# Layer 2 of a four-layer network: convolutions over row pairs, and coarse filters made in groups of row pairs

### Which function is being tuned?

```python
def conv(x, w, b):                       # 3x3, 'SAME', 64 -> 64 channels
    return lax.conv_general_dilated(x, w, (1, 1), 'SAME', ...) + b
def resblock(x, w1, b1, w2, b2):
    return conv(leaky_relu(conv(x, w1, b1), 0.1), w2, b2) + x
y = avgpool(x, 4)                        # 32 x 32
y = block(y, blk1...)                    # 3 resblocks = 6 convolutions
y = maxpool(y, 2)                        # 16 x 16
y = block(y, blk2...)                    # 6 convolutions more
wt = conv(y, tok_w, tok_b)               # 1x1: 576 coarse filters per pixel
wt = image.resize(wt, bilinear)          # to 128 x 128
out = sum over 9 taps of xp[tap] * wt[tap]
# xp: x padded at the edges
```

### What does the change do?

The twelve convolutions now take the two rows of a pair (a row and the next one) as the 128 input rows of the weight, and give two output rows: 3 columns of taps x 2 blocks of row pairs, 6 matmuls instead of 9 (`pairs2`, made on the host). Activations lie twice, once shifted by one row, so no edge rows are exchanged. The six large convolutions are cut in two pieces of rows, and the cut moves up a row from one convolution to the next. The bias and leaky ReLU of the hidden results are one ScalarE function (`Prelu`), the residual adds are on VectorE, each in two operations, one for each half of the partitions. The first four weights are loaded at the end of layer 1 into the space of layer 1's PROD (`PRE`). The coarse filters are made in 5 groups, of 4 row pairs (128 partitions) each but the last, in staging tiles HI, MID and LOW, and 30 transfers place them in WT. Two of the bulk loads of layer 3's weights are issued after the sixth tile of the output.

The lines taken out stand in the kernel above (the per-tap loops, the copies of `fill`, the memsets of WTS and WT, `halves` and `stack`); here are the lines that take their place, with some unchanged ones between:

```diff
         lines = sb("lines", [128, 3])
         V = sb("V", [128, 3, 3])
                 sp.dma_start(t[:], k[name]).then_inc(const_loaded, 16)
 
         def halo(copy, t):
 
...
+CUTS = (11, 10, 9, 8, 7, 6)
+NPRE = 4
+FQ = 5
...
         SC16 = sb("SC16", [128, 1])
+        WPF = WP[:, 0:(12 - NPRE) * 12, :].rearrange("p n c -> p (n c)").rearrange("p (w x b c) -> p w x b c", w=12 - NPRE, x=3, b=2)
...
         def _(sp):
+            for w in range(12 - NPRE):
+                sp.dma_start(WPF[:, w], k["pairs2"][:, w + NPRE]).then_inc(weights_loaded[w], 16)
             for t, src in tables:
                 sp.dma_start(t, src).then_inc(tables_loaded, 16)
             sp.wait_ge(tables_loaded, 16 * len(tables))
...
+            act.dma_start(bias[:], k["bias2"]).then_inc(const_loaded, 16)
+            def scatter(odd):
+                ins = nc.scalar.activation(YP[UP_ if odd else LO, R2 + odd:R2 + odd + R2, 1:1 + S1], BS[UP_, odd:R1:2, :], ACT.Identity,
+                                           bias=norm[UP_, 1:2], scale=SC16[UP_, 0:1])
+                ins.then_inc(filled, 1)
+            act.wait_ge(scale_ready, 1)
+            scatter(0)
+            scatter(1)
+            def hidden(n, w, a, b, cols):
+                act.wait_ge(conv_done, n + 1)
+                d, ps = starts(w), psum(n, a, b, cols)
+                nc.scalar.activation(d[LO, a:b, 1:1 + cols], ps[LO], ACT.Prelu, bias=bias[LO, w:w + 1], alpha=0.1).then_inc(hid_ready, 1)
+                nc.scalar.activation(d[UP_, a + 1:b + 1, 1:1 + cols], ps[UP_], ACT.Prelu, bias=bias[UP_, w:w + 1], alpha=0.1
+                                     ).then_inc(hid_ready, 1)
+            for w, i, a, b in large:
+                if w % 2 == 0:
+                    hidden(2 * w + i, w, a, b, S1)
+            for w, n, a, b in small:
+                if w % 2 == 0:
+                    hidden(n, w, a, b, S2)
...
+            def conv(n, w, a, b, cols):
+                for t in range(6):
+                    x, blk = t // 2, t % 2
+                    mm = nc.tensor.matmul(psum(n, a, b, cols), weight(w, x, blk), ends(w)[:, a + blk:b + blk, x:x + cols],
+                                          start=t == 0, stop=t == 5)
                 mm.then_inc(conv_done, 1)
+            for w, i, a, b in large:
+                if i == 0:
+                    if w == 0:
+                        pe.wait_ge(pre_loaded, 16 * NPRE)
+                    elif w >= NPRE:
+                        pe.wait_ge(weights_loaded[w - NPRE], 16)
+                if w == 0:
+                    if i == 0:
+                        pe.wait_ge(sides_cleared, 4)
+                        pe.wait_ge(lines_cleared, 4)
+                        pe.wait_ge(filled, 4)
+                elif w % 2:
+                    pe.wait_ge(hid_ready, 2 * w + 2 * i)
+                else:
+                    pe.wait_ge(res_ready, 2 * (w - 1) + 2 * i)
+                conv(2 * w + i, w, a, b, S1)
+            for w, n, a, b in small:
+                pe.wait_ge(weights_loaded[w - NPRE], 16)
+                if w == 6:
+                    pe.wait_ge(pooled_ready, 2)
+                elif w % 2:
+                    pe.wait_ge(hid_ready, 12 + w - 5)
+                else:
+                    pe.wait_ge(res_ready, 12 + w - 6)
+                conv(n, w, a, b, S2)
...
+            for t in (YP, HP, YQ, HQ):
+                nc.gpsimd.memset(t[:, :, 0:t.shape[2]:t.shape[2] - 1], 0.0).then_inc(sides_cleared, 1)
+            pool.wait_ge(sides_cleared, 4)
+            nc.gpsimd.memset(YE[C:C + 1, :, :, :], 1.0).then_inc(image_cleared, 1)
...
+            def fill(odd):
+                v.tensor_scalar(YP[UP_ if odd else LO, odd:odd + R2, 1:1 + S1], BS[LO, odd:R1:2, :], SC16[LO, 0:1], norm[LO, 1:2],
+                                ALU.mult, ALU.add).then_inc(filled, 1)
+            def residual(n, w, a, b, cols):
+                dve.wait_ge(conv_done, n + 1)
+                d, ps = starts(w), psum(n, a, b, cols)
+                for part, at in ((LO, a), (UP_, a + 1)):
+                    e = d[part, at:at + b - a, 1:1 + cols]
+                    v.scalar_tensor_tensor(e, ps[part], bias[part, w:w + 1], e, ALU.add, ALU.add).then_inc(res_ready, 1)
...
+            fill(0)
+            fill(1)
...
+                if w % 2:
+                    residual(2 * w + i, w, a, b, S1)
+            dve.wait_ge(res_ready, 12)
+            dve.wait_ge(sides_cleared, 4)
+            v.tensor_tensor(MX[:, 0], YP[LO, 0:R1, 1:1 + S1:2], YP[LO, 0:R1, 2:1 + S1:2], ALU.max).then_inc(widest, 1)
+            v.tensor_tensor(MX[:, 1], YP[UP_, 1:1 + R1, 1:1 + S1:2], YP[UP_, 1:1 + R1, 2:1 + S1:2], ALU.max).then_inc(widest, 1)
+            dve.wait_ge(widest, 2)
+            v.tensor_tensor(YQ[LO, 0:R2, 1:1 + S2], MX[:, 0, 0:R1:2], MX[:, 1, 0:R1:2], ALU.max).then_inc(pooled_ready, 1)
+            v.tensor_tensor(YQ[UP_, 1:1 + R2, 1:1 + S2], MX[:, 0, 1:R1:2], MX[:, 1, 1:R1:2], ALU.max).then_inc(pooled_ready, 1)
+            for w, n, a, b in small[:-1]:
+                if w % 2:
+                    residual(n, w, a, b, S2)
                 if w == 9:
...
+            w, n, _, _ = small[-1]
+            dve.wait_ge(conv_done, n + 1)
+            ps = psum(n, 0, R2, S2)
+            for part, at, first, edge in ((LO, 0, 1, 0), (UP_, 1, 2, R2 - 1)):
+                old = YQ[part, at:at + R2, 1:1 + S2]
+                for d in range(2):
+                    v.scalar_tensor_tensor(YE[0:C, first:first + 2 * R2 - 1:2, d, :], ps[part], bias[part, w:w + 1], old, ALU.add, ALU.add)
+                shape = [C, 2, S2]
+                v.scalar_tensor_tensor(YE[0:C, (S2 + 1) * at, :, :], bc(ps[part, edge:edge + 1], shape), bias[part, w:w + 1],
+                                       bc(old[:, edge:edge + 1], shape), ALU.add, ALU.add
+                                       ).then_inc(edges_ready, 1)
...
+        NF2 = TAPS * C
+        HOLD = WP[:, CHP:3 * CHP, :].rearrange("p n c -> p (n c)")
+        HI, MID, LOW = (HOLD[:, 3 * NF2 * n:3 * NF2 * (n + 1)].bitcast(BF16).rearrange("p (s t h c) -> p s t h c", s=3, t=TAPS, h=2)
+                        for n in range(3))
+        REST = HOLD[:, 9 * NF2:11 * NF2].rearrange("p (n f) -> p n f", n=2)
...
+        def filters(i, u):
             n0, n1 = CUT[u]
+            rows = 128 if QORDER[i] < FQ - 1 else 32
+            return P[0:rows, (2 * i + u) % 8, 0:(n1 - n0) * C]
+        def span(i, u):
+            n0, n1 = CUT[u] if u is not None else (0, TAPS)
+            return 128 if QORDER[i] < FQ - 1 else 32, n0, n1
+        def held(t, i, u=None):
+            rows, n0, n1 = span(i, u)
+            slot, h = ((0, 0), (1, 0), (0, 1), (1, 1), (2, 1))[QORDER[i]]
+            return t[0:rows, slot, n0:n1, h, :]
+        def rest(i, u=None):
+            rows, n0, n1 = span(i, u)
+            return REST[0:rows, i % 2, n0 * C:n1 * C].rearrange("p (t c) -> p t c", t=n1 - n0)
+        def fresh(i, u):
+            return filters(i, u).rearrange("p (t c) -> p t c", c=C)
+        def place(issuer, part, m, h=None):
+            t = (HI, MID, LOW)[part]
+            ins, src = WT[32 * part:32 * part + 32, m], t[32 * (m % 4):32 * (m % 4) + 32, m // 4]
+            if m < S2 // 2:
+                issuer.dma_start(ins, src).then_inc(placed[m], 16)
+            else:
+                issuer.dma_start(ins[:, :, h, :], t[0:32, 2 * h, :, 1, :]).then_inc(placed[m], 16)
...
+            for part, ready in enumerate((hi_ready, mid_ready, low_ready)):
+                sp.wait_ge(ready, 2)
+                place(sp, part, 0)
+            for m in range(1, S2 // 2 + 1):
+                if m == 4:
+                    for t, src in ahead[:-2]:
+                        sp.dma_start(t, src).then_inc(ahead_loaded, 16)
+                    sp.wait_ge(low_ready, 4)
+                if m == 8:
+                    sp.wait_ge(low_ready, 5)
+                for part in range(3):
+                    for h in range(2 if m == S2 // 2 else 1):
+                        place(sp, part, m, h)
...
             for n in range(NT):
+                if n == 6:
+                    for m in range(S2 // 2 + 1):
+                        sp.wait_ge(placed[m], 96 if m == S2 // 2 else 48)
+                    for t, src in ahead[-2:]:
+                        sp.dma_start(t, src).then_inc(ahead_loaded, 16)
...
+            def high(i):
+                act.wait_ge(wt_done, i + 1)
+                for u in range(2):
+                    ins = nc.scalar.activation(held(HI, i, u), fresh(i, u), ACT.Copy)
                 ins.then_inc(hi_ready, 1)
+            def middle(i):
+                act.wait_ge(rest_ready, i + 1)
+                nc.scalar.activation(held(MID, i), rest(i), ACT.Copy).then_inc(mid_ready, 1)
+            high(0)
+            for i in range(FQ):
+                if i + 1 < FQ:
+                    high(i + 1)
+                middle(i)
...
+            for i in range(FQ):
+                if i == 4:
```

(118 more changed lines are left out.)

99 lines of the change are left out of this document (13 added, 86 removed).

### Where does the old version spend its time?

One profiled execution on the slowest core, in us unless ns is written; L12 is line 12 of the kernel. 1 busy time (PEld: TensorE's weight loads), 2 busy tenths in 40 slices (PEclk: granted clock), 3 DMA queues, 4 the chain that ended last, 5 costly groups with the idle time before them and its releaser, 6 DMA issues. The chain is left out here.

```text
span 1070.4 us, 12960 instructions; the slowest of 8 cores (1059.3 to 1070.4 us)
## 1 busy us (share of the span) xinstructions
PE 900.4 (84%) x4698; PEld 689.6 (64%) x4698; DVE 727.3 (68%) x1043; ACT 357.6 (33%) x542; POOL 370.7 (35%) x258
## 2 busy tenths in 40 slices
PE   0567898999676999999999994886599986989995
PEld 0455698999635888877887882335144435979992
DVE  3799969877248488889987435113999982997006
ACT  3378749574075241222111110001801112761000
POOL 0000000000000006767777506200877862983005
PEclk9989999899877999999999997899999996895558
DMA  8000000000341000000000008300601113000005
GB/s 174 0 1 1 1 1 2 1 1 1 89 99 42 1 1 1 1 1 1 0 1 1 2 1 111 45 1 23 229 21 43 44 44 109 1 1 2 1 1 158
DMA packets 41872, 33.50 MB, mean 31 GB/s; under 512 B 22257, under 2 KB 39889, under 8 KB 40178
## 3 DMA queue, kind: packets, MB, share of 16 engines
q1 hardware_dynamic: 40034, 32.20, 12.8%
q10 hardware_dynamic: 1776, 0.47, 0.3%
HBM read 24.27 MB, written 4.19 MB: 27 GB/s over the span
## 5 line engine op out<-in xcount | busy, mean ns | idle before, releaser
L1056 POOL TENSOR_TENSOR lines<-lines,b_PROD 128x1024 f32<-128x1024 f32 x64 | 156.7, 2448 | 123.6 <-DVE b_PROD L1157 117.2
L221 DVE TENSOR_TENSOR a_D<-a_iota,a_COORD 128x1024 f32<-128x1024 f32 x96 | 116.4, 1214 | 20.6 <-PE a_P L389 20.6
L314 ACT ACTIVATE a_D<-a_D 128x1024 f32<-128x1024 f32 x96 | 105.5, 1099 | 52.4 <-DVE a_D L221 52.2
L389 PE MATMUL a_P<-a_D 128*128 128x128 f32 x768 | 100.1, 283 | 25.1 <-DVE a_D L539 22.3
L389 PEld LDWEIGHTS a_P<-a_D 128*128 128x128 f32 x768 | 92.6, 194 | 39.7 <-DVE a_D L539 33.5
L1050 POOL MEMSET lines<- 128x1152 f32 x2 | 2.1, 1058 | 323.4 <-POOLq L58 323.4
L1157 DVE SCALAR_TENSOR_TENSOR b_PROD<-b_P,b_b3m,b_Y 128x1024 f32<-128x1024 f32 x64 | 81.8, 1281 | 29.3 <-PE b_P L1034 29.1
L940 PE MATMUL b_P<-b_G,b_W0P 128*128 128x512 f32 x288 | 92.9, 410 | 6.4 <-ACT b_W0P L845 6.4
L1652 DVE TENSOR_TENSOR WP<-d_P,g_G 128x512 f32<-128x512 f32 x144 | 90.7, 683 | 4.5 <-PE d_P L1576 3.7
L406 PE MATMUL a_P<-lines,a_XT 128*128 128x128 f32 x768 | 89.2, 280 | 4.5 <-ACT lines L320 3.1
L406 PEld LDWEIGHTS a_P<-lines,a_XT 128*128 128x128 f32 x768 | 88.7, 197 | 5.6 <-issue 5.6
(11 more groups left out here) (320 smaller groups left out, 1527.9 us busy)
## 6 DMA issues: line engine op xcount, KB each, us to landing
WP<-in_w_pairs_dram SPq DMA_DIRECT2D x4, 2080.0 KB, 13.8
a_D<-in_x_dram SPq DMA_DIRECT2D x8, 512.0 KB, 12.4
lines<-in_x_dram SPq DMA_DIRECT2D x8, 512.0 KB, 13.8
lines<-lines SPq DMA_DIRECT2D x128, 32.0 KB, 3.3
out_dram<-lines SPq DMA_DIRECT2D x4, 1024.0 KB, 5.5
WP<-in_blocks_dram SPq DMA_DIRECT2D x12, 288.0 KB, 6.8
a_XT<-in_interp_dram SPq DMA_DIRECT2D x1, 768.0 KB, 7.1
lines<-in_w_dram SPq DMA_DIRECT2D x4, 144.0 KB, 3.6
```

The source lines that it names most:

```text
L221: return nc.vector.tensor_tensor(D[:, g % UN], bc(iota[:, :].unsqueeze(1).unsqueeze(1), [128, 2, GR, 128]), bc(COORD[:, :, at:at + GR].uns ...
L314: nc.scalar.activation(flat(g), flat(g), ACT.Abs).then_inc(abs_ready, 1)
L389: mm = nc.tensor.matmul(P[:, ROWS[g % 4], 128 * r:128 * r + 128], D[:, g % UN, 0, r, :], D[:, g % UN, 1, r, :], start=True, stop=True)
L1056: nc.gpsimd.tensor_tensor(pair(T, p), pair(T, p), PROD[:, (p * ADDS + t - 1) % NS], ALU.add).then_inc(added, 1)
```

### How long did it take before?

| | us |
|---|---|
| median of 3 runs | 1069.69 (1067.84 to 1072.0) |
| span of the profiled execution (slowest core) | 1070.4 |
| spans of the 8 cores | 1059.3 to 1070.4 |
| TensorE busy | 900.4 (84%) |
| VectorE busy | 727.3 (68%) |
| ScalarE busy | 357.6 (33%) |
| GpSimd busy | 370.7 (35%) |

### What was expected?

Layer 2's serial coarse path was taken to set the end: 34 us gained up to the stores into YE plus 20.5 in the coarse filters, 54.5 in sum, with the product loop unchanged, giving 1015 us, between 1004 and 1027.

### What happened to the run time?

The edit saved 4.9% of the run time.

The changed kernel took 1017.49 us (median of 4 runs, 1015.85 to 1018.38). The ratio to the kernel before, measured beside it, is 0.9509, with a 95% interval of 0.949 to 0.9529: about 52.5 us less. In some runs, of the kernel before too, one die ran at a lower clock; the ratios leave these out.

A forecast was written before the change was run, and what follows sets the result against it.

The forecast's parts named there:

- Six matmuls for nine, and pieces whose evictions hide each other: Layer 2's convolutions: large ones take 32 to 36 us without gaps, the pool 3 us, three small pairs 16 us.
- An early load of weights starts the convolutions 4.5 us sooner: Start of layer 2: preloaded weights let the first convolution begin about 4.5 us earlier, near 652.5; TensorE's 9.54 us idle was on weights.
- The coarse filters' stretch falls from 33.6 to 13 us: Before layer 2's first product: about 9 us for every group's remainder, then one placing transfer of about 3.3 us; 20.5 us gained.
- The product loop is unchanged, later placements stay hidden: Layer 2's product loop: taken as unchanged, no gain or loss; later placements have a tile's time each and stay hidden.

### Why was the prediction right, and where its steps were not?

The main cause of the measured outcome, a ratio of 0.951, is that a serial chain became shorter: nothing of layer 2's product loop can start before the coarse path is through, and from the first convolution to the first product this path took 120.7 us before the change (85.3 and 35.4) and 64.6 us after it (50.3 and 14.3), on the mean of the cores. Undone one by one, each part gave its share back: with nine taps' matmuls instead of six the kernel took 1035.9 us, with the large convolutions in one piece 1029.4 us, and with the old coarse stage 2.15% more, some 23 us, all against 1017.5 us. The three add up to some 54 us, near the 52.5 gained.

- *Six matmuls for nine, and pieces whose evictions hide each other.* Right in mechanism. The prediction put the large convolutions at 36 us, the small ones at 16, and together with the pool it had them over in 55.5 us; the means are 50.3 us. The idle gaps of 1.34 and 1.92 us between large convolutions are gone, as it said. On the slowest core they are 52.2, counted to the start of the last matmul: 34.2 us for the large ones, 2.9 for the pool and 15.4 for the small ones. On six of the other cores they are 49.5, because TensorE had the full clock sooner at the start and kept it at the pool; that difference between cores the prediction did not have.
- *An early load of weights starts the convolutions 4.5 us sooner.* Wrong in size and cause. From the start of layer 1's last norm operation to the first convolution are 6.23 us instead of 8.81, 2.6 us less (2.2 with layers 0 and 1 counted in), and with the early load taken back only 0.7 us return on average. The prediction read the old 9.54 us of waiting as a wait for weights. But on all eight cores TensorE began 0.14 to 0.23 us after VectorE's second edge copy, so what held it were VectorE's clears of whole tiles, its fill and its copies. Of these the clears of whole tiles and the copies went away; what holds the start now are VectorE's fills and small clears.
- *The coarse filters' stretch falls from 33.6 to 13 us.* Right in size: 35.4 to 14.3 us with the convolution's last eviction in both, 21.1 gained where 20.5 were forecast. The path in it is not the forecast one, which was some 9 us until every group's remainder is there and then a placing transfer of 3.3 us. On every core the loop's first matmul was released by VectorE's last remainder, 11.3 us after the last store into YE on the slowest core, and the transfer was hidden behind it. The remainders took longer and the transfer cost nothing, so the good sum is in part luck.
- *The product loop is unchanged, later placements stay hidden.* This step failed: the loop took 101.5 us instead of 99.1. The placements did stay hidden, for in the loop's first 10 us TensorE waited only 0.24 us, and for GpSimd, and the loop is back at 98.9 us with the same transfers once the operands have 128 rows. The new operands of 65 and 96 rows (used partitions) are what cost it: the granted clock fell to 0.50 in the coarse stage and came back only some 8 us into the loop, where every matmul took about twice its time (1.91 us for a pair of adds instead of 1.02) and VectorE waited. The prediction did not look at the rows in use at all.

The predicted gain was 54.5 us and the measured one about 52.5; the errors (2 us too much gain at the start, 5 too little in the convolutions, 2.4 too much in the loop) partly cancelled, so a total so close is partly luck. The stretches of the profiled executions add up to 55.4 us, some 3 us more than the timed ratio; they are one execution each, in which the other layers also vary by 1 to 2 us.

The clock bears on one statement of the Trainium skill, page "TensorE: Matmul & The Clock Gate", section "What's actually happening": "the default state is throttled, and activity releases the throttle". After a pause, with 128 rows in use, the traces agree: in the product loop before the change the clock was 0.54 and then 1.00. In the coarse stage they agree only with 128 rows, where the clock was 1.00 after a pause of 2.86 us. By the sentence alone the clock would have stayed up in the busy coarse stage, and the 3.5 us that 128 rows gave back would never have been lost. With 65 rows they do not agree: with the old coarse stage behind the new convolutions TensorE was busy 29.16 of 32 us and had 0.50 throughout. Here the measurement decides.

### What carries over to other kernels?

When a path is serial, cut each step into pieces whose order lets the eviction of one hide behind the matmuls of the next; here that alone was worth 12 us of 1070, the gaps of 1.5 to 1.7 us and the clock that they cost together. Stack independent rounds on idle partitions: five groups of 128 partitions did in 14.3 us what seventeen rounds of 32 did in 35.4, transfers included. But look at the granted clock before taking unused zero rows out of a matmul's operands: they cost nothing in columns, and putting them back gave 3.5 us in these two stretches (1.1 to the first product, 2.4 in the loop). The whole kernel's ratio, 0.9464 with an interval of 0.9403 to 0.9526, is too uncertain to show that gain against 0.9509.

### What did the runs show of the hardware?

- The same f32 matmuls with 32 output rows had a granted clock of 1.00 with operands on 128 partitions (TensorE busy 19.05 of 30.5 us) and 0.50 with operands on 65 (busy 29.16 of 32 us). In the new coarse stage 20 matmul instructions took 8.46 us with 65 rows and 5.21 us with 128. Whether the 65 rows or the 96 of the loop's operands held the clock down after the loop's start wasn't tried apart.
- With the large convolutions in one piece, TensorE waits 3.26 us at the pool and the clock falls to 0.50. On one core it stayed there for the small convolutions (2.90 us each), on another it was back from the third on (1.58 us), within one execution of one program; the convolutions took 67.0 us on six cores and 63.0 us on two. In the changed kernel the wait there is 2.86 us, and the clock had fallen on two cores (2.90 us for the first small convolution) and not on six (1.57 us).
- Two VectorE fills (64x256, f32) took 2.99 us while GpSimd read and wrote the image, and 1.50 us while it cleared tiles. The first of the two took 0.83 us either way. The second took 2.13 us instead of 0.63: on the core looked at it started 0.06 us after the start of GpSimd's first operation on the image, which took 2.05 us, and ended 0.14 us after the end of it. The Trainium skill, page "SBUF — State Buffer", section "Who interferes with whom", says that `tensor_scalar` in a two-port mode and GpSimd block each other for a whole instruction; these numbers fit that, and no run here isolates it.
